# A routed feed-forward kernel: the closing tile's second expert in plain fp32, and a filler of matmuls on zeros

## The diff under test

Unit 8 takes its first and second products in plain fp32. Its weights come from the input tensors in DRAM by three transfers (two quarters of `w_in`, one of `w_out`) into the space of `ctx_t_sb`, instead of by a copy of the split weights. ScalarE makes one more copy of the turned tokens of the last tile (`keep_last`, placed between `bend(5, 1)` and `keep_x2t(7)`). VectorE's `merge` writes the hidden values of unit 8 to `hid_last` in SBUF; `keep_hi` and `hidden_low` of unit 8 are gone. `keep_warm(26)`, 26 matmuls of zeros into `ps_y[0]`, stands between `turn_probs(ATT[5])` and `end_warm()`. All else is in the same order.

```diff
+        x2t_last = sb("x2t_last", [P, KC, P])
+        hid_last = sb("hid_last", [P, 2, 2, P])
...
+        wo_last = ctx_t_sb[:, 0:2].rearrange("p g k (h d) -> p (g k h) d", d=D)
+        wi_last = ctx_t_sb[:, 2:4]
...
+                if u == UNITS - 1:
+                    sp.wait_ge(scores_done, len(ATT))
                 for q in range(2):
-                    sp.dma_start(wi_sel[:, b:b + 1, q].bitcast(F32), wi_all[:, bass.ds(expert_of[u], 1), q].bitcast(F32)
-                                 ).then_inc(wi_chosen[b][q], 16)
+                    if u == UNITS - 1:
+                        sp.dma_start(wi_last[:, q].unsqueeze(1),
+                                     w_in.rearrange("p k (e q f) -> p e q k f", e=E, q=2)[:, bass.ds(expert_of[u], 1), q]
+                                     ).then_inc(wi_last_loaded[q], 16)
...
+            def keep_last():
+
+                act.wait_ge(x2_turned, SLOTS)
+                act.copy(x2t_last[:, :, :], ps_turn[:, :].rearrange("p (k n) -> p k n", k=KC)[:, :, P:]
+                         ).then_inc(x2t_last_done, 1)
...
             bend(8, 0)
-            keep_hi(8, 0)
             bend(8, 1)
-            keep_hi(8, 1)
...
             merge(8, 0)
-            hidden_low(8, 0)
             merge(8, 1)
             take_first()
-            hidden_low(8, 1)
             take_second()
...
+                if u == UNITS - 1:
+                    pe.wait_ge(wi_last_loaded[q], 16)
+                    pe.wait_ge(x2t_last_done, 1)
+                    for c in range(2):
+                        for k in range(KC):
+                            w = wi_last[:, q, k, c * P:(c + 1) * P]
+                            last = pe.matmul(hid_ps(u, q)[:, c], w, x2t_last[:, k], start=(c == 0 and k == 0),
+                                             stop=(k == KC - 1), skip_group_check=True)
+                    last.then_inc(first_done, 1)
+                    return
...
+                if u == UNITS - 1:
+                    pe.wait_ge(wo_last_loaded, 16)
+                    pe.wait_ge(hid_done, n + 1)
+                    for c in range(2):
+                        last = pe.matmul(y_of(u, 1), hid_last[:, q, c], wo_last[:, 2 * q + c, :], start=False,
+                                         stop=(q == 1 and c == 1), skip_group_check=True)
+                    last.then_inc(second_done, 1)
+                    return
...
             turn_probs(ATT[5])
+            keep_warm(26)
             end_warm()
```

More of the change, by code:

```diff
@@ L157, in xattn_ffn @@
         bias_chosen = [sem(f"bias_chosen{i}") for i in range(WI_BUFS)]
+        wi_last_loaded = [sem(f"wi_last_loaded{q}") for q in range(2)]
+        wo_last_loaded = sem("wo_last_loaded")
         stored = [sem(f"stored{i}") for i in range(2)]
@@ L215, in xattn_ffn @@
         x2t_lo_done = sem("x2t_lo_done")
+        x2t_last_done = sem("x2t_last_done")
         first_done = sem("first_done")
@@ L260, in hid_ps, with hid_of @@
             return ps_hid[q][:, :].rearrange("p (c n) -> p c n", c=2)[:, :, toks_of(u)]
-        def hid_of(u, q, low):
-            if u == UNITS - 1:
-                return (x2t_lo if low else x2t_hi)[:, 0, :, q * P:(q + 1) * P]
+        def hid_of(q, low):
             return (hid_lo if low else hid_hi)[:, q]
@@ L351, in choose_weights @@
                 b = u % WI_BUFS
+                if u == UNITS - 1:
+                    sp.wait_ge(scores_done, len(ATT))
                 for q in range(2):
-                    sp.dma_start(wi_sel[:, b:b + 1, q].bitcast(F32), wi_all[:, bass.ds(expert_of[u], 1), q].bitcast(F32)
-                                 ).then_inc(wi_chosen[b][q], 16)
+                    if u == UNITS - 1:
+                        sp.dma_start(wi_last[:, q].unsqueeze(1),
+                                     w_in.rearrange("p k (e q f) -> p e q k f", e=E, q=2)[:, bass.ds(expert_of[u], 1), q]
+                                     ).then_inc(wi_last_loaded[q], 16)
+                    else:
+                        sp.dma_start(wi_sel[:, b:b + 1, q].bitcast(F32),
+                                     wi_all[:, bass.ds(expert_of[u], 1), q].bitcast(F32)).then_inc(wi_chosen[b][q], 16)
                     if q == 0:
@@ L357, in choose_weights @@
                                      ).then_inc(bias_chosen[b], 16)
+                if u == UNITS - 1:
+                    sp.dma_start(wo_last[:, :, :].unsqueeze(1),
+                                 w_out.rearrange("p (e c) d -> p e c d", e=E)[:, bass.ds(expert_of[u], 1)]
+                                 ).then_inc(wo_last_loaded, 16)
             load_x(0)
@@ L593, in keep_hi @@
                 act.wait_ge(hid_done, n + 1)
-                if 0 < u < UNITS - 1:
+                if u:
                     act.wait_ge(second_done, n - 1)
-                act.copy(hid_of(u, q, 0), hid_ps(u, q)).then_inc(hid_hi_done, 1)
+                act.copy(hid_of(q, 0), hid_ps(u, q)).then_inc(hid_hi_done, 1)
             def wi_hi(e):
@@ L738, in _ @@
             bend(5, 1)
+            keep_last()
             keep_x2t(7)
@@ L859, in merge @@
                     k = EC + 2 * q + c
-                    last = dve.scalar_tensor_tensor(out=hid_ps(u, q)[:, c], in0=hid_ps(u, q)[:, c],
+                    dst = hid_last[:, q, c] if u == UNITS - 1 else hid_ps(u, q)[:, c]
+                    last = dve.scalar_tensor_tensor(out=dst, in0=hid_ps(u, q)[:, c],
                                                     scalar=bias_sel[:, u % WI_BUFS, k:k + 1],
@@ L868, in hidden_low @@
                 dve.wait_ge(hid_hi_done, n + 1)
-                if 0 < u < UNITS - 1:
+                if u:
                     dve.wait_ge(second_done, n - 1)
-                dve.tensor_tensor(hid_of(u, q, 1), hid_ps(u, q), hid_of(u, q, 0).bitcast(F32), ALU.subtract
+                dve.tensor_tensor(hid_of(q, 1), hid_ps(u, q), hid_of(q, 0).bitcast(F32), ALU.subtract
                                   ).then_inc(hid_lo_done, 1)
@@ L1170, in first_product @@
                 n, s = 2 * u + q, min(u, SLOTS - 1)
-                pe.wait_ge(wi_chosen[u % WI_BUFS][q], 16 * (u // WI_BUFS + 1))
+                if u < UNITS - 1:
+                    pe.wait_ge(wi_chosen[u % WI_BUFS][q], 16 * (u // WI_BUFS + 1))
                 if u:
                     pe.wait_ge(hid_lo_done, n - 1)
+                if u == UNITS - 1:
[8 more added lines that the diff above has]
+                    return
                 pe.wait_ge(x2t_hi_done, s + 1)
@@ L1213, in second_product @@
                         toks = slice((t - tiles_of(u)[0]) * P, (t - tiles_of(u)[0] + 1) * P)
-                        pe.matmul(y_of(u, t), hid_of(u, q, 0)[:, c, toks], weight(0, c), start=False, stop=False,
+                        pe.matmul(y_of(u, t), hid_of(q, 0)[:, c, toks], weight(0, c), start=False, stop=False,
                                   skip_group_check=True)
-                        pe.matmul(y_of(u, t), hid_of(u, q, 0)[:, c, toks], weight(1, c), start=False, stop=False,
+                        pe.matmul(y_of(u, t), hid_of(q, 0)[:, c, toks], weight(1, c), start=False, stop=False,
                                   skip_group_check=True)
@@ L1221, in second_product @@
                         toks = slice((t - tiles_of(u)[0]) * P, (t - tiles_of(u)[0] + 1) * P)
-                        last = pe.matmul(y_of(u, t), hid_of(u, q, 1)[:, c, toks], weight(0, c), start=False,
+                        last = pe.matmul(y_of(u, t), hid_of(q, 1)[:, c, toks], weight(0, c), start=False,
                                          stop=(q == 1 and c == 1), skip_group_check=True)
```

## The program it belongs to

```python
x = x + xattn(layernorm(x), ctx, mask)       # masked softmax attention, per batch row
n = layernorm(x)
top = argmax(softmax(n @ Wg.T))              # one of two experts per token
h0 = gelu(n @ W0a.T + b0a);  out0 = h0 @ W0b.T + b0b
h1 = relu(n @ W1a.T + b1a);  out1 = h1 @ W1b.T + b1b
x = x + where(top == 0, out0, out1)
```

## Where the time went without the edit

| | value |
|---|---|
| time, median of 3 runs | 100.79 us |
| profiled execution, its time | 101.35 us |
| profiled execution, its span | 99.6 us |
| PE busy | 85.7 us (86%) |
| VectorE (DVE) / ScalarE (ACT) / GpSimd (POOL) busy | 73.6 / 68.7 / 56.5 us |
| granted PE clock 38.0 to 42.0 us | 1.00 |
| granted PE clock 42.0 to 43.0 us | 0.64 |
| granted PE clock 43.0 to 44.5 us | 0.50 |
| granted PE clock 44.5 to 46.0 us | 0.60 |
| granted PE clock 46.0 to 50.0 us | 1.00 |

### Its profile

One profiled execution on the slowest core, in us unless ns is written; L12 is line 12 of the kernel. 1 busy time (PEld: TensorE's weight loads), 2 busy tenths in 40 slices (PEclk: granted clock), 3 DMA queues, 4 the chain that ended last, 5 costly groups with the idle time before them and its releaser, 6 DMA issues.

```text
span 99.6 us, 2744 instructions
## 1 busy us (share of the span) xinstructions
PE 85.7 (86%) x867; PEld 76.5 (77%) x867; DVE 73.6 (74%) x236; ACT 68.7 (69%) x186; POOL 56.5 (57%) x79
## 2 busy tenths in 40 slices
PE   3999877898778895599999999999999999999900
PEld 3976546637547785379998999999999999999800
DVE  5365986999999899987878759559596687573710
ACT  2377899989999999925976855657857466635200
POOL 3970615388838879775047788158976061733150
PEclk9999999999999999958999999999999999999995
DMA  0999999999598229879449995599999961112011
GB/s 29 323 299 329 436 380 413 397 379 381 216 381 274 67 66 366 314 185 399 172 111 328 423 393 184 165 322 359 383 406 366 376 266 64 53 59 105 0 53 53
DMA packets 12593, 25.58 MB, mean 257 GB/s; under 512 B 1698, under 2 KB 6946, under 8 KB 12324
## 3 DMA queue, kind: packets, MB, share of 16 engines
q1 hardware_dynamic: 10994, 21.18, 58.7%
q0 software_dynamic: 1536, 4.23, 11.8%
q10 hardware_dynamic: 50, 0.00, 0.0%
HBM read 10.53 MB, written 4.23 MB: 148 GB/s over the span
## 4 chain that ended last, share of the span: by engine, by line
PE 49%; ACT 17%; DMA 9%; DVE 9%; SPq 7%; issue 4%; POOLq 1%; POOL 1%; ACTq 0%
DMA x_sb<-x 9%; PE ps_hid L1185 8%; PE ps_hid L1187 7%; PE ps_hid L1191 7%; PE ps_y L1214 7%; PE ps_y L1216 7%; PE ps_y L1222 7%; ACT probs L545 4%; ACT square L558 3%; PE ps_turn L1165 3%; ACT xc L587 3%; DVE wi_all L832 2%; DVE stats L762 2%; SPq L307 2%; SPq L301 2%
## 5 line engine op out<-in xcount | busy, mean ns | idle before, releaser
L454 POOL DMA_INDIRECT out<-wo,slot_rows x16 | 15.5, 971 | 14.2 <-DVE wo L878 7.9
L860 DVE SCALAR_TENSOR_TENSOR ps_hid<-ps_hid,bias_sel,xc 128x256 f32<-128x256 f32 (+1 forms) x36 | 15.2, 472 | 7.0 <-ACT xc L587 6.8
L439 POOL DMA_INDIRECT routed<-rows,place x16 | 17.2, 1073 | 5.7 <-issue 4.0
L587 ACT ACTIVATE xc<-ps_hid,bias_sel 128x256 f32<-128x256 f32 (+1 forms) x36 | 14.5, 459 | 7.9 <-PE ps_hid L1191 7.9
L1185 PE MATMUL ps_hid<-x2t_hi,wi_sel 128*128 128x256 f32 (+1 forms) x72 | 19.0, 296 | 0.0
L1187 PE MATMUL ps_hid<-x2t_hi,wi_sel 128*128 128x256 f32 (+1 forms) x72 | 18.3, 287 | 0.0
L1214 PE MATMUL ps_y<-wo_all,hid_hi 128*128 x64 | 16.0, 283 | 0.0
L1216 PE MATMUL ps_y<-wo_all,hid_hi 128*128 x64 | 15.7, 280 | 0.0
L1185 PEld LDWEIGHTS ps_hid<-x2t_hi,wi_sel 128*128 128x128 f32 x72 | 14.1, 196 | 0.7 <-issue 0.7
L1187 PEld LDWEIGHTS ps_hid<-x2t_hi,wi_sel 128*128 128x128 f32 x72 | 14.1, 196 | 0.0
L871 DVE TENSOR_TENSOR hid_lo<-ps_hid,hid_hi 128x512 fp32r<-128x512 f32 x16 | 11.0, 689 | 4.2 <-ACT hid_hi L596 4.0
(11 more groups left out here) (98 smaller groups left out, 176.4 us busy)
## 6 DMA issues: line engine op xcount, KB each, us to landing
wi_sel<-wi_all SPq DMA_DIRECT2D x18, 512.0 KB, 4.5
x_sb<-x SPq DMA_DIRECT2D x8, 256.0 KB, 7.3
ctx_t_sb<-ctx_t SPq DMA_DIRECT2D x8, 256.0 KB, 7.3
ctx_sb<-ctx SPq DMA_DIRECT2D x8, 256.0 KB, 8.6
slot_rows<-routed SPq DMA_DIRECT2D x7, 260.0 KB, 2.8
bias_sel<-act_bias SPq DMA_DIRECT2D x9, 132.0 KB, 4.6
wi<-w_in SPq DMA_DIRECT2D x1, 1024.0 KB, 7.7
wo<-w_out SPq DMA_DIRECT2D x1, 1024.0 KB, 11.1
```

Source lines behind the costliest of these rows:

```text
L439: pool.indirect_dma_start(routed, bass.IndirectOffsetOnAxis(ap=place[:, t:t + 1], axis=0), rows[:, t], None).then_inc(scattered[A.a], 16)
L454: pool.indirect_dma_start(out, bass.IndirectOffsetOnAxis(ap=ids, axis=0), out_sb[:, s % 2, t], None).then_inc(stored[s % 2], 16)
L587: last = act.activation(curve[:, q, c, toks_of(u)], hid_ps(u, q)[:, c], ACT.Gelu, bias=bias_sel[:, u % WI_BUFS, 2 * q + c:2 * q + c + 1])
L860: last = dve.scalar_tensor_tensor(out=hid_ps(u, q)[:, c], in0=hid_ps(u, q)[:, c], scalar=bias_sel[:, u % WI_BUFS, k:k + 1], in1=curve[:, q ...
```

## Measured

New time over old: 1.018, so slower.

The changed kernel took 102.77 us, the median of 4 runs (102.50 to 103.05), against 100.80 us (100.45 to 101.75): ratio 1.018, 95% interval 1.010 to 1.026. It is slower by 1.8%, and 99.7 us was forecast.

A forecast was written before the change was run, and what follows sets the result against it. It took slot 3's reloaded rows to bound the middle, and PE, then VectorE's last sum, to bound GpSimd's last send. Sum: 100.8 - 1.0 (end) - 0.1 (middle) = 99.7 us, range 98.4 to 101.0.

The forecast's parts named there:

- the tail: Unit 8 to the last send: fewer, plain fp32 matmul records let the last send start near 94.6, 1.0 us earlier.
- the worth of the clock: After PE's 1.84 us idle ahead of 40.65: matmuls on zeros keep the clock up, shrinking some 4.2 us by 2.1.
- neither depends on PE's clock: Slot 3's normed rows at 53.92, after a DMA reload, and slot 2's at 46.25 were said not to depend on PE's clock.
- the 0.1 us that the middle was to gain: Middle of the kernel: of the 2.1 us, only 0.1 counted, since PE met slot 3's rows without slack.
- the prediction's own way to a slower kernel: PE arrives early, idles about 1 us ahead of each of slots 2 and 3, and the clock falls there: 101.8 us.

The follow-up runs named there:

- the whole change but a wide opening: The changed kernel with its 40 opening matmuls on zeros given as 10 of 512 columns; 100.30 to 103.09 us, median 102.04, against 101.55 before.

## Looking back

### Why the prediction was wrong

**The main cause.** The kernel got slower because its 26 matmuls on zeros made the two transfers late that bring slot 3 and slot 5 back from DRAM: slot 3 by 0.53 us and slot 5 by another 1.17 us, counted from the scatters that they wait for. Added alone to the kernel before, the 26 matmuls gave 103.32 us against 101.09; the changed kernel without them took 98.98 and 99.85 us. At slot 5 it is their number that does it. They put 52 more instructions into PE's stream, a matmul and a weight load each, and a 16 KB instruction packet, which holds one DMA engine for 0.95 us, then starts 2.27 to 2.70 us after the last scatter of the final block of tokens was issued. The last data packets of the scatters stand in line behind it: in the changed kernel it runs from 61.12 to 62.08 us, nearly all scatter packets have ended by 61.72, and the last three run one by one from 62.06 to 62.95. The reload waits for them and comes 5.56 to 6.34 us after the scatter. That held with 26 full matmuls, with 26 matmuls of one column, and with 52 more instructions in the opening and none in the pause. In the four kernels with 14 more instructions or fewer, the packet starts 3.44 us or more after the scatter, when these packets have ended, and the reload comes at 4.44 to 4.52 us.

That the packet is PE's own fits the counts and is not proven beyond them: PE has 1762 matmul and weight load records in the changed kernel, about 252 for each of the seven packets, and no other engine has more than 234 records in that whole execution. The Trainium skill, "Runtime: NRT & Kernel Launch", section "Instruction fetch mechanics", says that each engine's instruction memory is refilled by DMA in blocks of 16 KiB, or 256 instructions; the size and the count agree with this trace. All this is read from one traced execution of each kernel.

**The sum of the loss**, from the two profiled executions (+1.19 us at the last send). Slot 3 is turned 0.53 us later. Slot 5's reload adds 1.17 of waiting, and PE's first matmuls after that turn are 1.72 us late in all. Another 0.44 us comes up to unit 8, by way of VectorE, which waits 1.44 us for an earlier store to leave its buffer:

```profile
76.43 0.69 DVE L899 TENSOR_TENSOR wo<-ps_y,slot_rows 128x512 f32<-128x512 f32 x1 [1.44 <-DMA out<-wo,slot_rows]
```

That makes 2.16 us at the start of unit 8, and the tail gives back 0.97. By medians the loss is 1.97 us, as the profiled run of before was one of its longer ones.

**Right: the tail.** The prediction took each fp32 product as two records of 0.11 us at 128 columns and 0.21 at 256, dropped the high copy and low subtraction, and came to 1.0 us. The sixteen records took 1.95 us, the eight 1.89, and the gain is 0.97 us.

**Right in kind, too large in size: the worth of the clock.** The prediction said that of 2.1 us won behind the pause only 0.1 would be left, because slot 3 arrives when DMA brings it. What was won was less: the attention readout and the first product behind it took 2.87 us in place of 4.04. PE had reached slot 3 without slack before; with the clock at 1.00 it idled 1.31 us there. The gain was lost in a wait, to the full.

**Wrong: the step that the reloaded rows do not depend on PE ("neither depends on PE's clock", said of slots 2 and 3), taken in the sum to mean that every slot comes when it came before.** Slot 5, where most was lost, does not stand in the prediction. The clock seems to move them little: the changed kernel without the filler ran the same stretch at 1.00, with its reload of slot 5 on time. But the sum left the DMA's schedule fixed, and no term stood for what else the filler adds, an instruction stream that is itself fetched by DMA. In place of the 0.1 us that the middle was to gain, PE came to unit 8 2.16 us later: 0.53 from slot 3, 1.17 from slot 5, and 0.44 behind it (the starts are rounded).

**Wrong: the prediction's own way to a slower kernel.** Slower was to come from a clock that falls in the new idle time. PE idled 1.31 us ahead of slot 3, and the granted clock stayed at 1.00. That 101.8 us was named for this way, not far from what was measured, is chance.

**Open in part: slot 3.** Its reload came 0.60 us later with the change. The distance from the fourth scatter ranges from 5.26 us with matmuls of one column in the pause to 7.14 us with seven wide ones, with no tie to the instruction count. An instruction packet has a hand in it in three of the eight kernels. With the filler alone added, and with the whole change but a wide opening, the last scatter packets start as the packet ends (48.74 and 48.72 us); with seven wide matmuls as filler it is a last packet of 4 bytes (49.41 us). In the changed kernel that packet ran earlier, from 45.78 to 46.78 us, and the last scatter packets took turns with packets of weight transfers on one engine, to 49.46 us. Whether the instruction packet had put that engine behind is not shown.

### What to carry to other kernels

Filler work on an idle engine is not free, even where it delays nothing on that engine: instruction packets of 16 KB run on the same DMA engines as the data, and with 52 more instructions one of them fell among the scatters. The same columns in few wide matmuls (7 of 512 in place of 26 of 128) did not delay slot 5, but they are no safe remedy: an earlier instruction packet then ran at the end of slot 3's scatters, slot 3 came late, and the kernel took 1.010 times the time of the kernel before (interval 0.9995 to 1.021). The plain fp32 unit with no filler at all gave the shortest executions (98.98 and 99.85 us). First ask what the stretch behind the pause waits for at its end: here a reload from DRAM, so a faster PE had nothing to win.

### What the runs showed that was not expected

- The clock after this pause is not settled by the pause alone. It fell to 0.50 after 1.84 us of idle time in the kernel before, and stayed at 1.00 after 1.75 us in the kernel with the fp32 unit alone.
- In the kernel before, the granted mean clock ran from 0.951 to 0.996 on one chip, with 101.55 us at the lowest and 101.15 at the highest, a difference of 0.40 us. In the changed kernel without the filler it was 1.000, 0.983 and 0.969 at 98.98, 99.85 and 101.19 us, so there a lower clock may have cost more; that was not traced.
- Seven instruction packets of 16 KB stand in each profile, and one holds a DMA engine for 0.95 us in the changed kernel and 1.30 us in the kernel before. Placed badly, one cost 1.17 us of a 100 us kernel.
- In all eight kernels the reload of slot 5 is issued 1.0 to 1.2 us after the last packet of the scatters has ended. In the changed kernel three of their 128 data packets were late, and the whole transfer waited for them.
